# Fewer warm-up products ahead of the first product of k, and its mix moved up

### What is the reference?

```python
# layer 1
g = sigmoid(x @ Wg[0] + bg[0])
h[t] = (1 - g[t]) * h[t-1] + g[t] * x[t]          # per sequence, h[-1] = 0
y = layernorm(x + h @ Wout.T + bout)
# layer 2
y_prev = concatenate([zeros, y[:, :-1, :]], axis=1)
xr = mu_r * y + (1 - mu_r) * y_prev
xk = mu_k * y + (1 - mu_k) * y_prev
r = sigmoid(xr @ W_r.T)
k_act = square(relu(xk @ W_k.T))
out = layernorm(y + r * (k_act @ W_v.T))
```

### What was edited?

In the list of TensorE the first run of warm-up products has four calls in place of five (eight products in place of ten), and the one call between `transpose_y(0, 1)` and `k_prod(0, 0)` is gone. In the list of VectorE `mix(0, 0, 0)`, which writes the first half of k's mixed input, stands ahead of `dot(3, 0)` in place of behind it, right behind `mix(0, 1, 0)`, the one for r. The other changed lines of TensorE's list are the same calls, broken into lines in another way.

```diff
-            stats1(0, 1); scan(1, 0); scan(1, 1); mix(0, 1, 0); dot(3, 0); mix(0, 0, 0); dot(3, 1); res1(1, 0)
+            stats1(0, 1); scan(1, 0); scan(1, 1); mix(0, 1, 0); mix(0, 0, 0); dot(3, 0); dot(3, 1); res1(1, 0)
...
-            keep_warm(); keep_warm(); keep_warm(); keep_warm(); keep_warm(); logits(0, 0); logits(0, 1)
-            keep_warm(); keep_warm(); attn(0, 0); logits(1); wg_rows(); attn(0, 1); keep_warm(); keep_warm()
+            keep_warm(); keep_warm(); keep_warm(); keep_warm(); logits(0, 0); logits(0, 1); keep_warm()
+            keep_warm(); attn(0, 0); logits(1); wg_rows(); attn(0, 1); keep_warm(); keep_warm()
             transpose_y(0, 0); keep_warm(); keep_warm(); keep_warm(); spread(2); attn(1, 0); transpose_y(0, 1)
-            keep_warm(); k_prod(0, 0); attn(1, 1); spread(3); r_prod(0, 0); v_prod(0, 0); attn(2, 0)
+            k_prod(0, 0); attn(1, 1); spread(3); r_prod(0, 0); v_prod(0, 0); attn(2, 0); k_prod(0, 1)
...
```

More of the change, by code:

```diff
@@ L864, in _ @@
             pe.wait_ge(s_ident, 1)
-            keep_warm(); keep_warm(); keep_warm(); keep_warm(); keep_warm(); logits(0, 0); logits(0, 1)
-            keep_warm(); keep_warm(); attn(0, 0); logits(1); wg_rows(); attn(0, 1); keep_warm(); keep_warm()
+            keep_warm(); keep_warm(); keep_warm(); keep_warm(); logits(0, 0); logits(0, 1); keep_warm()
+            keep_warm(); attn(0, 0); logits(1); wg_rows(); attn(0, 1); keep_warm(); keep_warm()
             transpose_y(0, 0); keep_warm(); keep_warm(); keep_warm(); spread(2); attn(1, 0); transpose_y(0, 1)
-            keep_warm(); k_prod(0, 0); attn(1, 1); spread(3); r_prod(0, 0); v_prod(0, 0); attn(2, 0)
[L869 to L873, removed]
+            k_prod(0, 0); attn(1, 1); spread(3); r_prod(0, 0); v_prod(0, 0); attn(2, 0); k_prod(0, 1)
+            transpose_y(1, 0); r_prod(0, 1); attn(2, 1); spread(4); transpose_y(1, 1); v_prod(0, 1); attn(3, 0)
+            r_prod(1, 0); k_start(1); k_prod(1, 0); k_prod(1, 1); r_prod(1, 1); attn(3, 1); transpose_y(2, 0)
+            spread(5); v_prod(1, 0); transpose_y(2, 1); attn(4, 0); v_prod(1, 1); r_prod(2, 0); k_start(2)
+            transpose_y(3, 0); k_prod(2, 0); k_prod(2, 1); spread(6); r_prod(2, 1); attn(4, 1)
+            transpose_y(3, 1); v_prod(2, 0); attn(5, 0); r_prod(3, 0); v_prod(2, 1); k_start(3)
             transpose_y(4, 0); k_prod(3, 0); r_prod(3, 1); k_prod(3, 1); attn(5, 1); transpose_y(4, 1)
```

### What does the profiler show before the change?

The page is one execution under the profiler, slowest core; times in us unless marked ns, Lnnn a source line. Parts: engine busy times, 40 slices in busy tenths (PEclk is TensorE's granted clock), DMA queues, the critical chain, the costliest instruction groups (busy, mean ns, idle before and its releaser), DMA issues.

```text
span 134.9 us, 2438 instructions
## 1 busy us (share of the span) xinstructions
PE 123.7 (92%) x722; PEld 110.0 (82%) x722; DVE 109.5 (81%) x210; ACT 103.6 (77%) x208; POOL 102.1 (76%) x143
## 2 busy tenths in 40 slices
PE   5959969999999999999999999999989899999920
PEld 5856859889999899889988999898988798989810
DVE  0087797999989997999998989899969966594791
ACT  3040765996887988999997999799977979995680
POOL 2068999479998998969898988987879720877561
PEclk9999999999999999999999999999999999999995
DMA  3899999995699270440009200030400040004237
GB/s 102 210 361 363 359 274 360 312 312 192 168 208 213 63 136 0 78 83 0 0 2 207 104 0 2 31 129 0 155 0 0 5 155 0 0 0 165 85 133 249
DMA packets 13325, 17.59 MB, mean 130 GB/s; under 512 B 768, under 2 KB 10624, under 8 KB 13312
## 3 DMA queue, kind: packets, MB, share of 16 engines
q1 hardware_dynamic: 12016, 13.63, 29.9%
q0 software_dynamic: 1008, 3.67, 14.7%
q10 hardware_dynamic: 288, 0.13, 0.6%
HBM read 9.57 MB, written 4.19 MB: 102 GB/s over the span
## 4 chain that ended last, share of the span: by engine, by line
PE 81%; POOL 6%; DMA 4%; DVE 3%; issue 2%; ACT 1%; POOLq 0%; SPq 0%; DVEq 0%
PE v_bank L847 20%; PE y_bank L836 19%; PE attn_bank L764 15%; PE k_bank L793 8%; DMA x_chan<-xT 4%; PE k_bank L816 4%; PE y_bank L782 4%; PE k_bank L803 3%; PE k_bank L811 2%; PE gate_bank L746 2%; POOL gx L292 2%; POOL x_tok L270 2%; DVE hidden L575 1%; PE y_bank L779 1%; PE k_bank L732 1%
## 5 line engine op out<-in xcount | busy, mean ns | idle before, releaser
L847 PE MATMUL v_bank<-wv,k_act 128*128 128x256 f32 x120 | 28.5, 381 | 0.5 <-issue 0.5
L847 PEld LDWEIGHTS v_bank<-wv,k_act 128*128 128x128 f32 x120 | 22.0, 190 | 3.5 <-issue 0.9
L333 POOL TENSOR_TENSOR o_tok<-o_tok,y_tok 128x512 f32<-128x512 f32 x14 | 18.4, 1321 | 2.3 <-DVE o_tok L646 2.3
L836 PE MATMUL y_bank<-wr,mixed_r 128*128 128x256 f32 x80 | 18.9, 380 | 0.0
L292 POOL TENSOR_TENSOR gx<-x_chan,gate_wide 128x512 f32<-128x512 f32 x14 | 18.6, 1359 | 0.3 <-issue 0.3
L318 POOL TENSOR_TENSOR norm<-norm,minus_half 128x4 f32<-128x4 f32 (+1 forms) x18 | 16.8, 932 | 1.5
L446 ACT ACTIVATE shifted<-y_bank,one_minus_mu 128x512 f32<-128x512 f32 x24 | 15.0, 686 | 3.6 <-PE y_bank L782 3.6
L299 POOL TENSOR_TENSOR hidden_lo<-hidden,hidden_hi 128x512 fp32r<-128x512 f32 x12 | 15.8, 1331 | 2.0 <-ACT hidden_hi L411 1.9
L836 PEld LDWEIGHTS y_bank<-wr,mixed_r 128*128 128x128 f32 x80 | 14.8, 190 | 1.9
L489 ACT ACTIVATE o_tok<-o_tok,norm 128x256 f32<-128x256 f32 x28 | 15.0, 596 | 1.4 <-POOL norm L322 1.4
L575 DVE TENSOR_TENSOR_SCAN hidden<-gate_bank,hidden,gx 128x512 f32<-128x512 f32 x12 | 14.9, 1268 | 0.0
(11 more groups left out here) (105 smaller groups left out, 316.8 us busy)
## 6 DMA issues: line engine op xcount, KB each, us to landing
x_tok<-x SPq DMA_DIRECT2D x8, 512.0 KB, 8.8
x_chan<-xT SPq DMA_DIRECT2D x7, 512.0 KB, 9.5
x_tok<-bias_tiles POOLq DMA_DIRECT2D x7, 512.0 KB, 5.2
out<-o_tok SPq DMA_DIRECT2D x7, 512.0 KB, 3.0
x_chan<-xT SPq DMA_DIRECT2D x2, 256.0 KB, 4.5
wout<-WoutT SPq DMA_DIRECT2D x1, 256.0 KB, 6.1
wk<-WkT SPq DMA_DIRECT2D x1, 256.0 KB, 8.6
wr<-WrT SPq DMA_DIRECT2D x1, 256.0 KB, 9.0
```

Source lines behind the costliest of these rows:

```text
L333: gp.tensor_tensor(pair(o_tok[s % ROW_BUFS], p), pair(o_tok[s % ROW_BUFS], p), pair(y_tok[s % ROW_BUFS], p), ALU.add).then_inc(s_res2, 1)
L836: last = t.matmul(y_bank[p][:, (k % 2) * C:(k % 2 + 1) * C], part[:, h, k * P:(k + 1) * P], w[:, h, :], start=(n == 0 and h == 0), stop=(n ...
L847: last = t.matmul(v_bank[:, (k % 2) * C:(k % 2 + 1) * C], k_act[s % 2][:, h, k * P:(k + 1) * P], wv[:, h, :], start=(h == 0), stop=(h == H ...
```

### What were the times without the change?

| what | value |
|---|---|
| median of 3 runs | 137.18 us (137.07 to 137.74) |
| profiled execution, its own time | 136.94 us |
| profiled execution, span | 134.9 us |
| TensorE busy | 123.7 us, 92% of the span |
| VectorE busy | 109.5 us, 81% |
| ScalarE busy | 103.6 us, 77% |
| GpSimd busy | 102.1 us, 76% |
| chain that ended last | TensorE 81%, GpSimd 6%, DMA 4%, VectorE 3% |
| TensorE idle time, largest waits | 1.5 us at the start, then 1.2, 1.2 and 0.6 us |

### What was expected?

The prediction took arrivals and GpSimd to bound the kernel up to about 20 us, then TensorE almost to the end. Its sum was 137.18 - 0.45 = 136.73 us, forecast as 136.7 us, between 136.0 and 137.7 us.

### What happened to the run time?

Faster: a run takes 0.54% less time than it did.

The changed kernel takes 136.48 us (median of 5 runs, 136.30 to 136.55); the kernel before, run beside it, takes 137.07 us. The ratio is 0.9946 with a 95% interval of 0.9930 to 0.9961, which at 137.07 us is a gain of 0.74 us (0.53 to 0.96 us). The difference of the two medians is 0.59 us. The profiled execution took 136.32 us, with a span of 134.4 us where it was 134.9 us before.

The account below looks back on a forecast made before the run.

Parts of the forecast that it names:

- The front saves nothing: Start of TensorE's list: two warm-up products fewer only lengthen the wait for the second logits' transfer, landing at 7.05 us; worth nothing.
- the saved 0.84 us: Start of TensorE's list: time of two of the ten warm-up products, which together take 4.18 us.
- a longer wait of up to 1.47 us: TensorE ahead of the second logits: idle time for their transfer, 0.63 us before, would grow to at most 1.47 us.
- The clock may fall in the longer wait: TensorE's front: clock halves, first norm's statistics reach GpSimd some 1.5 us late, end about 138.3 us; slower by over 0.5%: 0.16.
- The pair's 0.45 us: TensorE ahead of k's first product: two warm-up products in the chain; removal saves 0.45 us, alone it becomes a wait.
- VectorE is 0.7 us early from there on: VectorE behind the dot after k's moved mix: everything runs about 0.7 us early, so the calls behind should follow TensorE.
- The sum, 0.45 us: Whole kernel: total gain, the pair's 0.45 us alone, taking 137.18 us to 136.73 us.
- no idle time for some 70 us: TensorE after 20.13 us: it never idles for some 70 us and bounds the kernel almost to the end.

### Why was the prediction right?

The main cause of the 0.59 us between the medians (ratio 0.9946, 0.9930 to 0.9961): leaving out the warm-up pair (two products that nobody reads) ahead of k's first product and moving k's mix up, together, let TensorE start the spread of step 3 (the products that spread that step's gate over the partitions) 6.07 us behind the spread of step 2 instead of 6.73 us, and all that follows comes that much earlier (105.2 us to the last operation of VectorE in both kernels). With these two edits and the ten products in front put back, the kernel took 136.49 us, against 136.48 us for the whole change and 137.03 us for the kernel before. Neither edit does it by itself: with the pair alone left out the kernel took 137.05 us, with the mix alone moved 137.04 us.

- *The front saves nothing, because the second logits wait for their transfer.* Right in the sum: eight products in place of ten, as the only change, gave 137.03 us against 137.03 us. The way was partly other than said. I had the saved 0.84 us turn into a longer wait of up to 1.47 us; in the profile of the changed kernel the wait fell from 0.63 to 0.26 us, since the first logits took 1.91 us at the start of TensorE's work instead of 1.03 us. In two other traces with eight products in front, of kernels that differ from the changed one only behind 20 us, the wait did grow, to 1.39 and 1.65 us.
- *The clock may fall in the longer wait, and the kernel end at about 138.3 us.* It did not. Behind the longest of those waits, 1.65 us, the second logits took 1.10 us, exactly as behind the 0.63 us of the kernel before.
- *The pair's 0.45 us come off the path, but only with the mix moved up.* Right, and shown on both sides: with the pair alone out, TensorE waits a listed 0.32 us for the mix and the time stays; with the mix moved and two pairs put in, the distance of the spreads grows by 0.90 us over the changed kernel, twice the pair's time.
- *VectorE is 0.7 us early from there on, so the calls behind follow.* Right, and needed: when the first statistics of step 1 were put ahead of the scans of step 2, which makes the scans 0.75 us later, TensorE waited 0.43 us at the spread and the kernel took 137.22 us against 137.09 us, so nothing of the gain was left. In the changed kernel the spread starts 0.28 us behind the scans' end; where the scan sets it, it starts 0.14 to 0.15 us behind. So only some 0.13 us of lead are unused.
- *The sum, 0.45 us.* The term was too small by the trace. There the stretch between the spreads lost 0.66 us: 0.45 us of the pair, 0.07 us at k's first product and 0.14 us at the spread. The last two I read as waits of TensorE on VectorE in the kernel before, which the profile counts as busy. The prediction took "no idle time for some 70 us" to mean no waits and put them at nothing; that was its step that was off. About 0.1 us went back in the front of the profiled execution, where the first spread came at 20.23 us in place of 20.13 us.
- *The forecast of 136.7 us, between 136.0 and 137.7 us.* The median moved from 137.07 to 136.48 us. Of the 0.25 us by which the sum of 136.73 us was too high, 0.11 us are its starting value: it began at 137.18 us, and the kernel before took 137.07 us this time. The other 0.14 us are the gain, 0.59 us instead of 0.45 us. The range held the time of the kernel before as well, so that the time fell into it says little for the mechanism; the experiments do that. The likeliest outcome was said to be within 0.5%, with a chance of 0.58. The ratio is 0.54% faster, with an interval from 0.39% to 0.70%, so it lies on the border to "faster by over 0.5%", which had 0.26.

What stays open: with the mix alone moved the trace has those two short waits gone (6.53 us between the spreads in place of 6.73 us), yet the timed runs show 0.02% with an interval of 0.11% faster to 0.07% slower. The first spread's start varied from 20.13 to 20.54 us over eight traces, whatever stood in front, and that is more than the 0.20 us in question. So the 0.21 us beyond the pair's 0.45 us rest on traces (6.07 and 6.08 us between the spreads in two kernels with both edits, 6.73 and 6.68 us in two with neither); in time, the gain with the ten products put back in front, 0.56 us (0.38 to 0.74 us), doesn't exclude 0.45 us.

### What carries over to other kernels?

When an engine with no idle time in its profile has filler work on the path, look at how close behind another engine's result the next calls start: a start 0.14 to 0.15 us behind a scan's end, in four traces, was the sign that the scan and not the list set it. Here taking the filler out paid only together with an edit that makes that other engine early, so time the two edits together before judging either alone. Here two filler products more or fewer ahead of calls that wait for a transfer changed nothing (137.03 against 137.03 us).

### What did the runs show of the hardware that was not expected?

The pace of TensorE in its first microseconds differs from execution to execution of nearly the same work, while the granted clock reads 1.00 in the first 10 us of all eight traces, the level of 2.4 GHz. (That holds for the kernel before too: its page has 9 tenths or more in the first slice, and the 5 tenths given for it under the profile before are TensorE's busy share.) After sixteen warm-up records the same four records of logits took 1.91 us in the changed kernel and 1.03 us in the kernel with two pairs, whose front is the same code. The stretch from 5 to 7 us (length, busy time and number of TensorE's records, granted clock, share of DMA, GB/s) for the changed kernel, and then for the one with two pairs:

```profile
5.00:7.00 2.00, 2.00 (x6) 1.00 0.89 264
```

```profile
5.00:7.00 2.00, 0.90 (x5) 1.00 0.89 236
```

The warm-up records ahead of them were long in both kernels: sixteen took 3.57 and 3.35 us up to the start of the logits, 0.22 and 0.21 us each, where four of the same products took 0.45 us at 22.76 us in the kernel before, 0.11 us each. So TensorE began at about half pace in both, and the point at which it came to full pace differed: ahead of the logits in the kernel with two pairs, and not before the first ones were done in the changed kernel. Records nearly twice as long at a granted clock that reads the same are what the lower of the two levels, 1.2 GHz, would give. That the clock was lower is inferred from the lengths; no row of the granted clock shows it. The Trainium skill (TensorE: Matmul & The Clock Gate, Part 1) says that the number of slow products at the start varies from run to run, and that clock events in traces can't be fully relied on. These traces agree with the first, with 1.91 against 1.03 us, and with the second if the long records are those of the lower level, since the clock beside them reads 1.00.

Once at speed, TensorE kept it over idle times of 1.39 and 1.65 us, with 1.10 us for the four records of logits behind them.
